# Pieces gathered between the stages and features two row blocks behind, in a four-layer graph network on one core

## The chip, the cores and the metric

The kernel runs on 1 NeuronCore of one Trainium2 chip. What counts is the time of the program on the device, in microseconds (us); lower is better. TensorE multiplies matrices, VectorE and ScalarE work on tiles element by element, GpSimd (POOL in the profile) does small work and issues the indirect DMAs, SyncE (SP) issues plain DMAs. The engines run at the same time and wait for one another by semaphores.

## The reference

There are 2048 nodes with 64 features `x` and a sparse weighted adjacency `adj` (2048 x 2048, some four entries per row beside the diagonal). Four graph layers follow each other, each with a residual and a layer norm. The first one is the costly one:

```python
S = A * dinv[:, None] * dinv[None, :]         # dinv = 1 / sqrt(row sums)
P = I + t[0] * S + t[1] * (S @ S)             # t = sigmoid(theta)
S = P * dinv2[:, None] * dinv2[None, :]       # dinv2 from P's row sums
S = S * mask_of_the_4_largest_per_row(S)
x = layernorm(x + (S @ x) @ W0.T + b0)        # layer 0
x = layernorm(x + 1 - 0.1 * x - 0.01 * sum(x * (A @ x), 1))   # layer 1
x = layernorm(x + l2_normalise(relu([x, (A @ x + x) / deg] @ W2 + b2)))
x = layernorm(x + (A @ x) @ W3)               # layer 3
```

## The kernel before

The 2048 rows are 16 row blocks of 128. The kernel has three stages.

**First stage (0 to about 135 us).** SyncE loads `adj` block by block; each block is scaled and split in two f16 parts (high and low), stored to DRAM as `r_pairs` (8 KB per row), and turned by TensorE, so that the whole matrix stays on the chip as `at`. Beside it TensorE lists, for each row block, the nodes with an entry in it (`lists`), and a few vectors are computed. This goes on until about 170 us.

**Middle stage (about 163 to 433 us).** For each row block the product of two steps is needed, block row by matrix. As the row block is sparse, only the listed rows are fetched. A row block consists of `units` (here one) of UNIT = 4 listed blocks of 128 rows. For unit v:

- GpSimd copies the unit's numbers out of `lists` (`pick`, L489), and for each of four slots b gathers the piece of `adjT` that is the left operand (`listed_f`, 64 KB, L498) and the rows of `r_pairs` that are the right operand (`slots`, 1 MB, L507). It waits for `listed_ready` before the first and for `slot_used[b]` (slot 3: `tile_ready`) before the second, that is, until the unit before has used them.
- SyncE loads the row block's own part (`own_l` and 1 MB into the fifth slot, L409 and L410) after `own_used`.
- ScalarE splits the high part of each piece (L658), VectorE the low part (L922).
- TensorE multiplies the own part (12 matmuls of 512 columns over four banks, as soon as each bank is evacuated) and the four slots (48 matmuls, L1171 to L1173), then signals `tile_ready`. After row block i it sums features: `aggregate(i - LAG)`, 48 matmuls of 64 columns, for the next layer, once `x1_ready` says that these features are there. LAG is 2.
- VectorE: `scale_row` multiplies the four banks by `g_bc` into `row` (L968) and frees them; `select` finds the 8 largest of each row and their places (L977, L978); `finish` (L995 to L1007) takes the four gathered feature rows, weighs and sums them, norms them (ScalarE takes the root, L671), and writes `x1` and its pair.
- GpSimd gathers the four feature rows of each node from `xw` (`gather_best`, four indirect DMAs, L521).

Before the change the order on VectorE in unit v is: split pieces (v+1, 0) and (v+1, 1); scale_row(v); split (v+1, 2) and (v+1, 3); select(v); finish(v-1); hand_over(v), two small copies that free `next_best` and `next_idx`. ScalarE splits the four pieces of v+1 and then takes the root for v-1. GpSimd's loop runs two units per turn: gather_unit(v), pick(v+1), gather_best(v-2). The order of each engine is fixed in the program; an engine never passes an instruction that waits.

**Between the stages** GpSimd waits for the lists, for all stores of `r_pairs` and `own_pairs`, reads the number of units, and gathers units 0 and 1 as far as their slots are free, while TensorE does the second of two vector products and VectorE makes the last lists.

**Last stage (433 us to the end).** Three more layers on what is in the chip's memory, with sums over `at`.

Of the kernel before, what the change touches and what calls it, by code (L numbers as in the profile page):

```python
# [32 lines left out]
P = 128  # L33
# [49 lines left out]
def graph_layers(nc, xT, x, adj, adjT, tables, theta, w0T, b0, w2, b2, w3, xw_dram, r_dram, own_dram, out):  # L83
# [12 lines left out]
    LAG = 2  # L96
# [8 lines left out]
    with ExitStack() as ctx:  # L105
# [23 lines left out]
        picks = [sb(f"picks{h}", [SLOT, UNIT, 2], U32) for h in range(2)]  # L129
        more_units = sb("more_units", [P, 1], U32)  # L130
# [61 lines left out]
        sum_out = at[:, HI, :, bass.ts(KB - 1, P)]  # L192
        own_in, own_t, own_f = [listed_f[:, h, :] for h in range(2)], listed_f[:, 2, :], listed_f[:, 3, :]
# [70 lines left out]
        picked = sem("picked")  # L264
        ident_ready = sem("ident_ready")
# [38 lines left out]
        idx_ready = sem("idx_ready")  # L304
        rows_gathered = sem("rows_gathered")
        last_gathered = sem("last_gathered")
        x1_ready = sem("x1_ready")
# [48 lines left out]
        def _(sp):  # L356
# [49 lines left out]
            sp.dma_start(own, r_dram[0:P, :]).then_inc(own_loaded, 16)  # L406
            with sp.Fori(1, KB) as i:
# [15 lines left out]
        def _(pool):  # L423
# [57 lines left out]
            more = unit_count(pool)  # L481
            units, total = more + 1, more * KB + KB

            def pick(v, h):

                i = v // units
                i = i if isinstance(i, int) else i.with_bounds(min_val=0, max_val=KB)
                slot0 = i * KB + (v % units) * UNIT
                nc.gpsimd.tensor_copy(picks[h][:, :, :], lists[:, bass.ds(slot0, UNIT), :]).then_inc(picked, 1)  # L489

            def gather_unit(v, h):

                first = isinstance(v, int) and v == 0
                wait_apart(pool, picked, v + 1)
                for b in range(UNIT):
                    if not first:
                        wait_apart(pool, listed_ready, v * UNIT + (b + 1 - UNIT))
                    pool.indirect_dma_start(  # L498
                        out=listed_f[0:SLOT, b, :], out_offset=None, in_=adjT,
                        in_offset=bass.IndirectOffsetOnAxis(ap=picks[h][:, b, 0:1], axis=0),  # L500
# [12 lines left out]
            def gather_best(v, last=False):  # L513

                if last:
                    wait_apart(pool, row_used, v + 1)
                else:
                    wait_apart(pool, idx_ready, v + 1)
# [921 lines left out]
```

## Time and profile before

| | |
|---|---|
| median of 3 runs | 520.87 us (515.11 to 523.41) |
| the profiled execution's own time | 521.45 us |
| its span in the trace | 519.1 us |
| mean granted TensorE clock | 0.952 |
| busy: TensorE (PE) | 418.1 us, 81% |
| busy: VectorE (DVE) | 346.2 us, 67% |
| busy: GpSimd (POOL) | 284.4 us, 55% |
| busy: ScalarE (ACT) | 153.9 us, 30% |
| DMA | 118.60 MB, mean 228 GB/s |

How to read it: the span is what the trace covers; the time of the execution is a little longer. A share of busy time is a mean over stages. TensorE's matmuls overlap in the records, so the distance between two starts says more than the duration of one (a matmul of 512 columns is shown as 379 ns, and the next starts 216 ns later). "Idle before" in brackets is the time for which an engine had nothing before an instruction, with what released it; "issue" means that it waited for nothing the profile shows. PEclk 1.00 is 2.4 GHz, and 1.2 GHz is the lower level.

### The profile page before, as it was taken

Reading aid. Unit: us, or ns where it says so; the run is one execution under the profiler, and the core shown is the slowest. Engines: PE = TensorE matmul, PEld = TensorE weight load, DVE = VectorE, ACT = ScalarE, POOL = GpSimd, SP = SyncE. Lnnn points to the kernel's source line nnn. Section 1 sums busy time; section 2 is a strip of 40 time slices with the busy share of each in tenths; the row PEclk is TensorE's granted clock in tenths of the full one; section 3 lists DMA queues with packets and bytes.
Section 4 is the critical chain, followed back from the end, with each engine's and each line's share of the span. In section 5 each row is a group of like instructions: output and inputs, shape, how many; then the busy total and the mean of one; then the engine's idle time right before and its main releaser. Section 6 shows DMA issues by size and latency. Waiting matters only on the chain.

```text
span 519.1 us, 14079 instructions
## 1 busy us (share of the span) xinstructions
PE 418.1 (81%) x5494; PEld 288.8 (56%) x5494; DVE 346.2 (67%) x822; ACT 153.9 (30%) x259; POOL 284.4 (55%) x349
## 2 busy tenths in 40 slices
PE   0885777878787999899999999899879924896991
PEld 0774776878785544445454444444445413795991
DVE  1544888879866167767876766876757776446736
ACT  4695977677344210111111011110110000111113
POOL 1545776766470457777777767777766250321000
PEclk9999999999999999999999999999989965798896
DMA  7979999884570698989988897888878100000001
GB/s 272 257 246 305 343 322 308 284 300 185 181 280 9 254 348 316 322 306 371 356 292 300 311 370 283 343 317 307 302 280 324 61 18 5 7 3 3 4 4 40
DMA packets 34486, 118.60 MB, mean 228 GB/s; under 512 B 13008, under 2 KB 19280, under 8 KB 21456
## 3 DMA queue, kind: packets, MB, share of 16 engines
q1 hardware_dynamic: 21120, 56.04, 32.2%
q0 software_dynamic: 13312, 61.75, 32.0%
q8 instruction: 44, 0.72, 0.5%
q14 instruction: 10, 0.08, 0.0%
HBM read 110.56 MB, written 18.87 MB: 249 GB/s over the span
## 4 chain that ended last, share of the span: by engine, by line
PE 25%; DMA 22%; DVE 20%; issue 14%; POOL 8%; ACT 7%; SPq 2%; DVEq 1%; POOLq 0%; ACTq 0%
PE bank L1171 7%; DMA listed_f<-adjT,picks 6%; PE bank L1173 6%; PE bank L1172 6%; DMA slots<-adj 5%; DMA row<-adj 4%; POOL slots L507 4%; DVE slots L770 4%; DMA gathered<-xw,gather_idx 4%; ACT slots L597 3%; DVE next_best L977 2%; POOL gathered L521 2%; DMA r_pairs<-slots 2%; PE bank L1370 2%; DVE stats L952 1%
## 5 line engine op out<-in xcount | busy, mean ns | idle before, releaser
L1171 PE MATMUL bank<-slots,listed 128*128 128x512 f16 x256 | 97.0, 379 | 0.0
L1172 PE MATMUL bank<-slots,listed 128*128 128x512 f16 x256 | 97.0, 379 | 0.0
L1173 PE MATMUL bank<-slots,listed 128*128 128x512 f16 x256 | 97.0, 379 | 0.0
L1229 PE MATMUL bank<-ident,slots 128*128 128x128 f16 x512 | 60.0, 311 | 39.8 <-ACT slots L597 39.4
L507 POOL DMA_INDIRECT slots<-r_pairs,picks x64 | 64.4, 1006 | 41.2 <-PE bank L1173 22.4
L1229 PEld LDWEIGHTS bank<-ident,slots 128*128 128x128 f16 x512 | 52.1, 145 | 43.5 <-ACT slots L597 28.6
L498 POOL DMA_INDIRECT listed_f<-adjT,picks x64 | 62.4, 975 | 23.5 <-issue 15.5
L521 POOL DMA_INDIRECT gathered<-xw,gather_idx x60 | 57.3, 955 | 26.2 <-issue 14.7
L658 ACT ACTIVATE listed<-listed_f,t_scaled 128x128 f16<-128x128 f32 x64 | 25.0, 400 | 104.8 <-DMA listed_f<-adjT,picks 101.6
L922 DVE SCALAR_TENSOR_TENSOR listed<-listed_f,t_scaled,listed 128x128 f16<-128x128 f32 x64 | 21.3, 350 | 47.3 <-ACT listed L658 43.5
L1171 PE MATMUL bank<-slots,at 128*128 128x64 f16 x512 | 50.2, 198 | 3.2 <-DVE slots L1092 3.2
L1172 PE MATMUL bank<-slots,at 128*128 128x64 f16 x512 | 50.2, 198 | 0.0
L1173 PE MATMUL bank<-slots,at 128*128 128x64 f16 x512 | 50.1, 198 | 0.0
L1171 PEld LDWEIGHTS bank<-slots,at 128*128 128x128 f16 x512 | 47.3, 101 | 4.6 <-DVE slots L1092 4.6
L1171 PE MATMUL bank<-x_mem,at 128*128 128x64 f16 x256 | 27.3, 202 | 26.7 <-DVE x_mem L1007 26.6
L1172 PEld LDWEIGHTS bank<-slots,at 128*128 128x128 f16 x512 | 47.2, 101 | 0.5
L1173 PEld LDWEIGHTS bank<-slots,at 128*128 128x128 f16 x512 | 47.2, 101 | 0.0
L1171 PEld LDWEIGHTS bank<-x_mem,at 128*128 128x128 f16 x256 | 24.3, 103 | 32.9 <-DVE x_mem L1007 32.6
L671 ACT ACTIVATE sd<-moments,eps_s 128x1 f32<-128x1 f32 x16 | 4.7, 294 | 125.5 <-DVE moments L955 125.5
L1173 PEld LDWEIGHTS bank<-slots,listed 128*128 128x128 f16 x256 | 25.1, 98 | 30.2
L1172 PEld LDWEIGHTS bank<-slots,listed 128*128 128x128 f16 x256 | 25.1, 98 | 30.1
L1171 PEld LDWEIGHTS bank<-slots,listed 128*128 128x128 f16 x256 | 25.1, 98 | 30.1
(201 smaller groups left out, 989.7 us busy)
## 6 DMA issues: line engine op xcount, KB each, us to landing
r_pairs<-slots SPq DMA_DIRECT2D x16, 1024.0 KB, 9.7
slots<-r_pairs SPq DMA_DIRECT2D x16, 1024.0 KB
slots<-adj SPq DMA_DIRECT2D x10, 1024.0 KB, 8.9
row<-adj SPq DMA_DIRECT2D x6, 1024.0 KB, 7.2
listed_f<-adjT SPq DMA_DIRECT2D x16, 64.0 KB, 9.4
own_pairs<-listed SPq DMA_DIRECT2D x16, 64.0 KB, 9.2
own_l<-own_pairs SPq DMA_DIRECT2D x16, 64.0 KB
listed_f<-adjT,picks POOLq DMA_INDIRECT x64, 3.7
```

The costliest lines, as they stand in the source:

```text
L498: pool.indirect_dma_start(out=listed_f[0:SLOT, b, :], out_offset=None, in_=adjT, in_offset=bass.IndirectOffsetOnAxis(ap=picks[h][:, b, 0:1 ...
L507: pool.indirect_dma_start(out=slots[0:SLOT, b].rearrange("p u n -> p (u n)"), out_offset=None, in_=r_dram, in_offset=bass.IndirectOffsetOn ...
L521: pool.indirect_dma_start(out=into[:, s, :], out_offset=None, in_=xw_dram, in_offset=bass.IndirectOffsetOnAxis(ap=idx[:, s:s + 1], axis=0) ...
L597: nc.scalar.activation(nat[u][:, HI, :], rows[u], ACT.Copy, scale=c_row[:, r:r + 1]) \
L658: nc.scalar.activation(listed[0:SLOT, b, HI, :], listed_f[0:SLOT, b, :], ACT.Copy, scale=t1_scaled[:, 0:1]) \
L770: nc.vector.scalar_tensor_tensor(nat[u][:, LO, :], rows[u], c_row[:, r:r + 1], nat[u][:, HI, :], ALU.mult, ALU.subtract).then_inc(lo_ready, 1)
L922: nc.vector.scalar_tensor_tensor(listed[0:SLOT, b, LO, :], listed_f[0:SLOT, b, :], t1_scaled[:, 0:1], listed[0:SLOT, b, HI, :], ALU.mult, ...
L977: step.link_apart(nc.vector.max(next_best[:, :], row[:, :]))
L1171: nc.tensor.matmul(acc, lhs_hi, rhs_hi, start=start, stop=False, skip_group_check=skip)
L1172: nc.tensor.matmul(acc, lhs_hi, rhs_lo, start=False, stop=False, skip_group_check=skip)
L1173: return nc.tensor.matmul(acc, lhs_lo, rhs_hi, start=False, stop=stop, skip_group_check=skip)
L1229: ins = nc.tensor.transpose(banks[t][:, :].bitcast(F16)[:, bass.ts(k, P)], nat[u][:, part, bass.ts(h * KB // 2 + k, P)], ident16[:, :])
```

## The change

Four things are done.

1. The pieces of units 2 to 5 (the third to the sixth unit) are gathered by GpSimd ahead of the middle stage into the tile `row`, which is free there. SyncE stores each unit's four pieces to a DRAM array `staged_dram` (256 KB each), before it starts on the loop of own rows. ScalarE's queue loads them from there into `listed_f`, four DMAs per unit, once the pieces of the unit before are split. GpSimd then issues only rows and features for these units. The first pieces are gathered before the waits for the stores; ScalarE waits for `own_stored` instead. VectorE waits for all four `staged_stored` before unit 0, as it writes `row`.
2. `finish` goes two row blocks behind, and stands between the split of slot 1 and `scale_row`. `best` and `best_idx` have two buffers, so the handover goes away; `gathered_used` says that the gathered rows are used. ScalarE takes the root between the splits of slots 1 and 2.
3. VectorE's loop runs two units per turn, and the first three units stand ahead of it.
4. `LAG` goes from 2 to 13: `aggregate(i - 13)` after row block i, so 13 of the 16 sums come after the last row block.

```diff
-    LAG = 2
+    LAG = 13
+    STAGED = range(2, 6)
...
+        staged_picks = sb("staged_picks", [SLOT, len(STAGED), UNIT, 2], U32)
...
-        best = sb("best", [P, 8], F32)
-        next_best = sb("next_best", [P, 8], F32)
-        next_idx = sb("next_idx", [P, 8], U32)
-        gather_idx = sb("gather_idx", [P, TOP], U32)
+        best = sb("best", [P, 2, 8], F32)
+        best_idx = sb("best_idx", [P, 2, 8], U32)
...
+        staged_f = row[:, :].rearrange("p (s b c) -> p s b c", b=UNIT, c=P)
...
@@ block.sync, ahead of the loop over own rows
+            for s in range(len(STAGED)):
+                sp.wait_ge(staged_gathered[s], 16 * UNIT)
+                sp.dma_start(staged_dram[s * P:s * P + P, :], row[:, s * UNIT * P:(s + 1) * UNIT * P]) \
+                    .then_inc(staged_stored[s], 16)
             with sp.Fori(1, KB) as i:
                 sp.wait_ge(own_used, i)
...
@@ block.gpsimd
+            def gather_piece(v, b, idx):
+                if not (isinstance(v, int) and v == 0):
+                    wait_apart(pool, listed_ready, v * UNIT + (b + 1 - UNIT))
+                pool.indirect_dma_start(out=listed_f[0:SLOT, b, :], ...).then_inc(listed_loaded[b], 16)
+            def gather_rows(v, b, idx):
+                if not (isinstance(v, int) and v == 0):
+                    if b < UNIT - 1:
+                        wait_apart(pool, slot_used[b], v)
+                    else:
+                        wait_apart(pool, tile_ready, v * CH)
+                pool.indirect_dma_start(out=slots[0:SLOT, b]..., ...).then_inc(r_loaded[b], 16)
             def gather_unit(v, h):
                 wait_apart(pool, picked, v + 1)
                 for b in range(UNIT):
+                    gather_piece(v, b, picks[h])
+                    gather_rows(v, b, picks[h])
+            def stage(v):
+                s = STAGED.index(v)
+                nc.gpsimd.tensor_copy(staged_picks[:, s], lists[:, bass.ds(slots_of(v), UNIT), :]).then_inc(picked, 1)
+                pool.wait_ge(picked, s + 2 + (v == STAGED[-1]))
+                for b in range(UNIT):
+                    pool.indirect_dma_start(
+                        out=staged_f[0:SLOT, s, b, :], ...).then_inc(staged_gathered[s], 16)
+            def gather_best(v, h, last=False):
+                wait_apart(pool, row_used, v + 1)
+                if not last:
+                    wait_apart(pool, gathered_used, v + 1)
...
             pool.wait_ge(lists_ready, 1)
+            pick(0, 0)
+            pool.wait_ge(picked, 1)
+            for b in range(UNIT):
+                gather_piece(0, b, picks[0])
             pool.wait_ge(slots_zeroed, 1)
             pool.wait_ge(xw_stored, 16)
             for u in range(DEPTH):
                 pool.wait_ge(r_stored[u], 16 * turns[u])
-            for h in range(2):
-                pool.wait_ge(own_stored[h], 16 * KB // 2)
             pool.wait_ge(tp_ready[3], KB)
-            pick(0, 0)
-            gather_unit(0, 0)
-            pick(1, 1)
-            gather_unit(1, 1)
+            for b in range(UNIT):
+                gather_rows(0, b, picks[0])
+            more = unit_count(pool)
+            units, total = more + 1, more * KB + KB
+            stage(STAGED[0])
+            stage(STAGED[1])
+            stage(STAGED[2])
+            pick(1, 1)
+            pool.wait_ge(picked, 5)
+            for b in range(UNIT):
+                gather_piece(1, b, picks[1])
+            stage(STAGED[3])
+            for b in range(UNIT):
+                gather_rows(1, b, picks[1])
             pool.wait_ge(lists_ready, 2)
-            pick(2, 0)
-            with pool.Fori(1, units * (KB // 2)) as pair:
+            for v in STAGED:
+                for b in range(UNIT):
+                    gather_rows(v, b, staged_picks[:, STAGED.index(v)])
+                gather_best(v - 2, v % 2)
+            pick(STAGED[-1] + 1, 0)
+            with pool.Fori(STAGED[-1] // 2 + 1, units * (KB // 2)) as pair:
                 for h in range(2):
                     v = pair * 2 + h
                     gather_unit(v, h)
                     pick(v + 1, 1 - h)
-                    gather_best(v - 2)
+                    gather_best(v - 2, h)
...
@@ block.scalar
-            def unit(v, after_first=True):
+            def unit(v):
                 for b in range(UNIT):
+                    if b == UNIT // 2 and not (isinstance(v, int) and v < 2):
+                        deviation0(v - 2)
                     split_listed(v + 1, b)
-                if after_first:
-                    deviation0(v - 1)
+                if isinstance(v, int) and v + 2 in STAGED:
+                    load_staged(v + 2)
...
+            def load_staged(v):
+                s = STAGED.index(v)
+                act.wait_ge(staged_stored[s], 16)
+                act.wait_ge(listed_ready, v * UNIT)
+                for b in range(UNIT):
+                    act.dma_start(listed_f[:, b, :], staged_dram[s * P:s * P + P, b * P:b * P + P]) \
+                        .then_inc(staged_loaded[b], 16)
...
@@ block.vector
-            def hand_over(v):
-                dve.wait_ge(row_used, v + 1)
-                step.done(nc.vector.tensor_copy(best[:, :], next_best[:, :]))
-                nc.vector.tensor_copy(gather_idx[:, :], next_idx[:, 0:TOP]).then_inc(idx_ready, 1)
...
-            def unit(v, after_first=True):
+            def unit(v, h):
+                first = isinstance(v, int) and v == 0
                 for b in range(UNIT // 2):
                     split_listed(v + 1, b)
+                if not (isinstance(v, int) and v < 2):
+                    finish(v - 2, h)
+                if not first:
+                    dve.wait_ge(row_used, v)
                 scale_row(v)
                 for b in range(UNIT // 2, UNIT):
                     split_listed(v + 1, b)
                 step.settle_apart()
-                select(v)
-                if after_first:
-                    finish(v - 1)
-                hand_over(v)
+                select(v, h)
             dve.wait_ge(g_ready, CH)
-            unit(0, after_first=False)
-            with dve.Fori(1, more * KB + (KB - 1)) as v:
-                step.enter(v - 1, 10)
-                unit(v)
-                step.leave(more * KB + (KB - 2))
+            for s in range(len(STAGED)):
+                dve.wait_ge(staged_stored[s], 16)
+            unit(0, 0)
+            unit(1, 1)
+            unit(2, 0)
+            with dve.Fori(2, units * (KB // 2)) as pair:
+                step.enter(pair - 2, 16)
+                unit(pair * 2 - 1, 1)
+                unit(pair * 2, 0)
+                step.leave(units * (KB // 2) - 2)
+            finish(more * KB + (KB - 3), 1)
```

## Rows read from the trace of the kernel before

**Rows 1.** The page, the chain of work that ended last, by engine

```profile
PE 25%; DMA 22%; DVE 20%; issue 14%; POOL 8%; ACT 7%; SPq 2%; DVEq 1%; POOLq 0%; ACTq 0%
```

**Rows 2.** Busy time by stretch, engines' busy us (instructions), granted clock, DMA share, GB/s

```profile
354.00:369.00 15.00, 13.18 (x103) 6.52 (x102) 10.85 (x21) 1.89 (x5) 11.49 (x14) 1.00 0.88 319
```

**Rows 3.** Timeline of GpSimd, unit 9: start us, duration us, instruction, idle before

```profile
293.71 0.94 POOL L498 DMA_INDIRECT listed_f<-adjT,picks  x1 [0.30 <-issue]
294.95 1.00 POOL L507 DMA_INDIRECT slots<-r_pairs,picks  x1 [0.30 <-issue]
...
309.05 0.94 POOL L498 DMA_INDIRECT listed_f<-adjT,picks  x1 [0.30 <-issue]
```

**Rows 4.** Timelines of TensorE, GpSimd and VectorE between the starts of units 1 and 2

```profile
181.38 0.39 PE L1171 MATMUL bank<-slots,own_l 128*128 128x512 f16 x1 [0.19 <-DVE row L968]
...
183.98 0.38 PE L1171 MATMUL bank<-slots,listed 128*128 128x512 f16 x1
...
187.59 1.00 POOL L507 DMA_INDIRECT slots<-r_pairs,picks  x1 [2.50 <-PE bank L1173]
188.90 0.94 POOL L498 DMA_INDIRECT listed_f<-adjT,picks  x1 [0.31 <-issue]
...
193.82 0.35 DVE L922 SCALAR_TENSOR_TENSOR listed<-listed_f,t_scaled,listed 128x128 f16<-128x128 f32 x1 [2.40 <-ACT listed L658]
194.09 1.28 DVE L968 TENSOR_TENSOR row<-bank,g_bc 128x512 f32<-128x512 f32 x2
...
194.83 0.39 PE L1171 MATMUL bank<-slots,own_l 128*128 128x512 f16 x1 [0.33 <-DVE row L968]
```

**Rows 5.** Timeline of VectorE, first and last instruction of one finish

```profile
313.10 0.41 DVE L995 TENSOR_TENSOR gathered<-gathered,best 128x256 f32<-128x256 f32 x1
...
316.67 0.22 DVE L1007 SCALAR_TENSOR_TENSOR x_mem<-x_mem  x1
```

**Rows 6.** A last feature gather and its use; DMA issues with median us to landing

```profile
200.50 0.94 POOL L521 DMA_INDIRECT gathered<-xw,gather_idx  x1 [0.30 <-PE bank L1173]
...
205.57 0.44 DVE L995 TENSOR_TENSOR gathered<-gathered,best 128x256 f32<-128x256 f32 x1 [0.96 <-DMA gathered<-xw,gather_idx]
...
listed_f<-adjT,picks POOLq DMA_INDIRECT x64, 3.7
...
g_bc<-xw,next_idx POOLq DMA_INDIRECT x4, 2.3
```

**Rows 7.** Timeline of TensorE, starts of units 6 and 15, and the sum ahead of 15

```profile
257.67 0.39 PE L1171 MATMUL bank<-slots,own_l 128*128 128x512 f16 x1
...
399.61 0.19 PE L1171 MATMUL bank<-x_mem,at 128*128 128x64 f16 x1
...
401.01 0.38 PE L1171 MATMUL bank<-slots,own_l 128*128 128x512 f16 x1
```

**Rows 8.** TensorE after two waits for features, and GpSimd in the unit behind

```profile
365.29 0.20 PE L1171 MATMUL bank<-x_mem,at 128*128 128x64 f16 x1 [1.64 <-DVE x_mem L1007]
...
383.64 0.20 PE L1171 MATMUL bank<-x_mem,at 128*128 128x64 f16 x1 [3.48 <-DVE x_mem L1007]
...
385.91 0.61 PE L1171 MATMUL bank<-slots,own_l 128*128 128x512 f16 x1
...
387.52 0.38 PE L1172 MATMUL bank<-slots,own_l 128*128 128x512 f16 x1
...
392.86 1.00 POOL L507 DMA_INDIRECT slots<-r_pairs,picks  x1 [2.34 <-PE bank L1173]
```

**Rows 9.** GpSimd and SyncE between the stages; the page's loads of the first stage

```profile
141.30 0.19 POOL L489 COPY picks<-lists 128x8 uint32<-128x8 uint32 x1 [5.56 <-issue]
...
169.72 0.34 SPq L410 DMA_DIRECT2D slots<-r_pairs  x1
174.22 1.01 POOL L507 DMA_INDIRECT slots<-r_pairs,picks  x1 [15.73 <-PE bank L1173]
...
row<-adj SPq DMA_DIRECT2D x6, 1024.0 KB, 7.2
```

More of the change, by code:

```diff
@@ L264, in graph_layers @@
         picked = sem("picked")
+        staged_gathered = [sem(f"staged_gathered{v}") for v in STAGED]
+        staged_loaded = [sem(f"staged_loaded{b}") for b in range(UNIT)]
+        staged_stored = [sem(f"staged_stored{v}") for v in STAGED]
         ident_ready = sem("ident_ready")
@@ L479, in _, with slots_of, pick @@
                 .then_inc(slots_zeroed, 1)
-            more = unit_count(pool)
-            units, total = more + 1, more * KB + KB
-            def pick(v, h):
+            def slots_of(v):
+                if isinstance(v, int) and v == 0:
+                    return 0
                 i = v // units
                 i = i if isinstance(i, int) else i.with_bounds(min_val=0, max_val=KB)
-                slot0 = i * KB + (v % units) * UNIT
+                return i * KB + (v % units) * UNIT
+            def pick(v, h):
+                slot0 = slots_of(v)
@@ L513, in gather_best @@
[L513 to L518, printed above, removed]
[L519 removed]
+                    gather_piece(v, b, picks[h])
[5 more added lines that the diff above has]
+                for b in range(UNIT):
+                    pool.indirect_dma_start(
+                        out=staged_f[0:SLOT, s, b, :], out_offset=None, in_=adjT,
+                        in_offset=bass.IndirectOffsetOnAxis(ap=staged_picks[:, s, b, 0:1], axis=0),
+                    ).then_inc(staged_gathered[s], 16)
@@ L672, in deviation0 @@
                     .then_inc(sd_ready, 1)
+            for h in range(2):
+                act.wait_ge(own_stored[h], 16 * KB // 2)
             for b in range(UNIT):
@@ L682, in _ @@
                 nc.scalar.mul(g_bc[:, bass.ts(q, CW)], G_BANKS[q][:, :], 1.0 / V_SCALE).then_inc(g_ready, 1)
-            unit(0, after_first=False)
-            with act.Fori(1, more * KB + (KB - 1)) as v:
+            def load_staged(v):
[5 more added lines that the diff above has]
+                        .then_inc(staged_loaded[b], 16)
+            for v in range(STAGED[-1]):
                 unit(v)
+            with act.Fori(STAGED[-1], more * KB + (KB - 1)) as v:
+                unit(v)
+            deviation0(more * KB + (KB - 3))
             deviation0(more * KB + (KB - 2))
@@ L1039, in _ @@
             step.settle_apart()
-            select(total - 1)
-            finish(more * KB + (KB - 2))
-            finish(more * KB + (KB - 1), gathered_last, next_best)
+            select(total - 1, 1)
+            finish(more * KB + (KB - 2), 0)
+            finish(more * KB + (KB - 1), 1, gathered_last, last_gathered, last_used)
             step = Steps(dve, late_step)
```

68 lines of the change are left out of this document (32 added, 36 removed).

## The prediction

> Units are counted from 0 here: unit v is row block v (each row block has one unit in this run, since there are 16 own products and 64 listed blocks), and the staged units are v = 2 to 5.
>
> **What bounds the kernel now.** I read the page first, then the chain of waits, then the engines' timelines of one unit, then the two places where the rhythm breaks. By the page's shares no engine is full, and the chain that ended last is spread over TensorE, DMA, VectorE and issue time [rows 1]. The timeline says more. From 186 to 384 us GpSimd issues indirect DMAs with nothing but the fixed 0.3 us between them: piece, rows, four times over, a pick, four feature gathers, then the next unit. From piece (9,0) to piece (10,0) that is 309.05 - 293.71 = 15.34 us [rows 3]. TensorE's own work is shorter: 12 matmuls take 183.98 - 181.38 = 2.60 us, so the 60 of a unit take 12.95, and 48 feature matmuls 1.40. DMA would allow about 13.2 us (share 0.88 of a 15 us stretch, [rows 2]). So the middle stage runs at GpSimd's issue rate, 15.34 us, plus a few hiccups: from S6 to S15 (S is the start of a unit's own product) it is 401.01 - 257.67 = 143.34, or 15.93 a unit [rows 7].
>
> A second loop lies just under that rate, and I rest the forecast on it. It is seen bare between units 1 and 2 [rows 4]: own product starts at 181.38; block 0 done, GpSimd may overwrite slot 0 at 187.59 (6.21 us later); the piece for slot 1 stands behind these rows in its program and starts 1.31 later; it lands, ScalarE and VectorE split it, and the row product follows at 194.09 (5.19 later), since VectorE takes the pieces of slots 0 and 1 before it scales the row; the first bank is free and the next own product starts at 194.83 (0.74). 6.21 + 1.31 + 5.19 + 0.74 = 13.45 us, the whole distance of the two units.
>
> **The change, part by part.**
>
> *VectorE's order.* Before, finish(v-1) came after select(v). Now finish(v-2) stands between the split of slot 1 and scale_row(v), that is, inside that loop. It takes 316.67 + 0.22 - 313.10 = 3.8 us [rows 5], 3.9 with the gap to the next instruction. The handover (two copies, 0.3 us) goes, outside of the loop. The loop becomes 13.45 + 3.9 = 17.35 us, more than GpSimd's 15.34, so it decides in every unit whose pieces GpSimd gathers itself (v = 6 to 15): GpSimd then waits some 2 us per unit for slot 0. Bounds: the 5.19 us were had with the DMA engines nearly full; at 17 us a unit their share falls to about 0.76. On idle DMA engines, at the end of the kernel, a gather lands after 2.3 us, against a median of 3.7 for the pieces [rows 6]; that is 1.4 less, and no reason allows more, as 1 MB of rows stands ahead here too: 15.95 to 17.35, and as much as 0.6 above, since pieces differ. I take 17.35, the row it is nearest to. Nine distances S6 to S15: 156.2 against 143.3, +12.8 (bounds 0 to +18).
>
> *Staging between the stages.* GpSimd gathers the first pieces right behind its memset, which ended at 141.30 - 5.56 = 135.7, instead of behind the pick at 141.3 [rows 9]: 4 x 1.25, then rows 4 x 1.31 to about 146.4, the unit count 1.2. Three staged groups (0.9 + 4 x 1.25 each) end near 165, the pieces of unit 1 near 171, the fourth group near 177. That is 16 gathers and 4 picks in time in which GpSimd waited (15.73 us before 174.22), so it costs nothing there; unit 0 starts as before, because vectors and TensorE set it. But SyncE now waits for the fourth group, stores it, and only then serves own_used: the 1 MB row of unit 1, issued at 169.72 before [rows 9], goes at about 180.8 (177 + 2.4 landing + store and issues), beside the 4 MB of unit 1's rows. A 1 MB load took 7.2 us in the first stage [rows 9] and can't take under 2.9 at the engines' 319 / 0.88 = 362 GB/s [rows 2]; I take 6.2, nearer to the row: S1 = 187.0 against 181.38, +5.6 (bounds +2 to +9). VectorE's wait for the four stores ends near 183 and is covered by this. TensorE stands idle 6 us ahead of S1 and comes back at the lower clock: +1.7 (below), S2 = 202.1 against 194.83.
>
> *Units 2 to 5.* Without their pieces GpSimd issues 8 gathers, 10.2 us a unit, and it is no bound. The loads by ScalarE's queue (4 per unit, some 0.35 us each, on an engine at 30%) have 5 us of room before they are needed. The next wait in line is the features': rows of slot 3 wait for the end of unit v-1 (12.95 + 1.0 for the handoff), then 1.31 + 3 x 1.25 to the last feature gather, 205.57 - 200.50 = 5.07 to its use [rows 6], 3.9 for finish, 0.74: 28.7 us for two units, 14.35 each against 15.7 before. So S3 = 217.4, S4 = 230.8; unit 5's last rows at S4 + 13.95 = 244.8, features and pick 6.7, piece 0 1.25: slot 0 of unit 6 is issued at 252.8, and 1.31 + 5.19 + 3.9 + 0.74 later S6 = 263.9 against 257.67: +6.2. What staging wins back (5 us in four units) is less than what it loses at S1 and S2.
>
> *Sums over the list, 13 blocks behind.* Takes 1.40 us per unit and TensorE's waits for features out of the middle stage, where TensorE has time to spare; nothing by itself. In the tail 11 of the 13 late blocks (15.4 us) run inside the 19 us in which the last unit is selected, gathered and normed. If that cover were gone they'd cost 15. The last block's sum comes behind them on a warm engine, 1.40 us instead of 2.27 at the lower clock [rows 7, 8]: -0.9. finish(13) ahead of the last row: 0, it ends as the last banks do.
>
> *Clock.* Ahead of 383.64 TensorE was idle 3.48 us; after it the 48 feature matmuls took 2.27 us against 1.40 in the unit behind, and the own product's first four took 1.61 us against 0.86, 1.2 GHz instead of 2.4, until about 387.2: some 3.5 us at half speed, 1.7 us lost [rows 7, 8]. A gap of 1.64 us left the granted clock at 1.00 [rows 2, 8]. In the new loop it is idle 17.35 - 12.95 = 4.4 us in each unit, ahead of the own product, and half speed there prolongs the loop itself. One row shows the fall, so I take it in a third of nine units: +5.1 (bounds 0 and +15.3). The Trainium skill (TensorE: Matmul & The Clock Gate, "HAM oscillation — how this bites in real kernels") has it that waits for data repeated in every tile bring the slow clock back in every tile. By that rule the sum would be 10.2 higher.
>
> **Sum.** Against the profiled execution's own 521.45 us (0.6 above the median): +6.2 + 12.8 + 5.1 - 0.9 = +23.2, so 544.65, rounded to 545. At the low bounds of loop and clock 521.45 + 6.2 + 0 - 0.9 = 527; at the high ones about 562.
>
> **Rivals.**
>
> *Cold in every unit (slower still).* Every gap of 4.4 us brings 1.2 GHz: 545 + 10 = 555. For it: 3.48 us were enough once. Against: the two blocks summed inside the last units cut their gaps. By the page's rule this case would be the likely one.
>
> *Finish is covered (no change).* If the slot 1 piece is there much earlier than 5.19 us, or a late S1 is made up, units 6 to 15 run at GpSimd's 15.34 again: 263.9 + 9 x 15.34 = 402.0 against 401.01, and 0.9 less at the end: 521.5. Against it: when unit 14 started 3.5 us late in the old kernel, GpSimd did wait 2.34 us for slot 0 [rows 8], so there is no reserve in the loop.
>
> *Staging pays (faster).* Its place is the start of unit 1: if the own row lands before 181.4 and the features reach VectorE before the banks are full, S6 = 194.8 + 4 x 13.5 = 248.8, and at 15.34 a unit S15 = 386.9, 14 us earlier: 506. It decides if finish fits in the time in which VectorE waits for the banks: the last unit's banks are complete 11 to 13 us after S, and slot 1's piece is split only 6.21 + 1.31 + 5.19 = 12.7 after S. It does not fit for looped pieces, and GpSimd would have to be ahead of the slots, which it can't be.
>
> **Numbers.** Forecast 0.40, cold in every unit 0.28, covered 0.20, faster 0.12. The runs shown spread over 1.6%, so 2% (510.5 to 531.3) is what can be told from no change. Slower by over 2%: all of the cold case, most of the forecast: 0.66. Within: the covered case and the forecast's low bound: 0.22. Faster: 0.12. The range leaves out the faster case and a little above: 518 to 562. The likeliest case alone spans 527 to 555.
>
> **What would show it.** Right: VectorE's finish directly ahead of the row product, row products some 17 us apart in units 6 to 15 and 14.4 in 2 to 5; GpSimd's rows for slot 0 waiting about 2 us for TensorE in each unit, where it never waited; TensorE's idle time named "row product" instead of "features", 4 us a unit, with a granted clock under 1.00 in stretches after 264; SyncE's second own row issued near 181. Wrong: if the pieces are split under 4 us after the rows of slot 0 are issued, the loop is no bound; if the own row is issued by 172, S1 is not late; if the distance is over 19, the clock is lost in every unit.

## The result, and the profile after

The changed kernel takes **570.06 us** (median of 4 runs, 564.5 to 572.26) beside 519.8 us for the kernel before: a ratio of 1.098, 95% interval 1.093 to 1.104. The forecast was 545 us, in a range of 518 to 562. The sign and the loop that was named are there; the size is not. A ratio is formed from the faster runs of each kernel alone (those within 1.5% of its fastest), so it can differ a little from that of the medians beside it.

The profiled execution took 571.26 us, with a span of 569.5 us and a mean granted clock of 0.802. The chain that ended last, by engine, from its page; it answers to [rows 1], and TensorE's share is up by 11 points:

```profile
PE 36%; DMA 23%; DVE 18%; issue 9%; ACT 7%; POOL 4%; SPq 2%; DVEq 1%; POOLq 0%; ACTq 0%
```

Two groups of instructions of the same page (busy us, mean ns of one | idle us before them, and what ended most of it):

```profile
L519 POOL DMA_INDIRECT slots<-r_pairs,picks x48 | 48.8, 1017 | 61.4 <-PE bank L1238 37.8
L1236 PE MATMUL bank<-slots,own_l 128*128 128x512 f16 x64 | 35.5, 555 | 55.7 <-DVE row L1032 48.3
```

GpSimd now stands idle 61.4 us in all before it gathers rows, more than half of it put down to TensorE, and TensorE waits for VectorE's row product before its own products. In units 6 to 14 GpSimd waits 3.2 to 5.4 us for slot 0, where about 2 were forecast. The mean of 555 ns for a matmul that takes 380 at the full clock is the first sign of the rest: own products run at the lower clock more often than not.

One whole turn of the new loop, unit 9 to unit 10, first TensorE (start us, duration us, instruction, idle before):

```profile
329.20 0.39 PE L1236 MATMUL bank<-slots,own_l 128*128 128x512 f16 x1 [4.24 <-DVE row L1032]
...
330.29 0.61 PE L1238 MATMUL bank<-slots,own_l 128*128 128x512 f16 x1
...
333.68 0.40 PE L1237 MATMUL bank<-slots,listed 128*128 128x512 f16 x1
...
343.63 0.38 PE L1238 MATMUL bank<-slots,listed 128*128 128x512 f16 x1
348.90 0.61 PE L1236 MATMUL bank<-slots,own_l 128*128 128x512 f16 x1 [4.89 <-DVE row L1032]
...
354.00 0.48 PE L1236 MATMUL bank<-slots,listed 128*128 128x512 f16 x1
```

and the other engines of the same turn, GpSimd, ScalarE and VectorE:

```profile
337.49 1.01 POOL L519 DMA_INDIRECT slots<-r_pairs,picks  x1 [4.33 <-DVE listed L986]
338.81 0.94 POOL L507 DMA_INDIRECT listed_f<-adjT,picks  x1 [0.30 <-issue]
343.45 0.40 ACT L707 ACTIVATE listed<-listed_f,t_scaled 128x128 f16<-128x128 f32 x1 [6.68 <-DMA listed_f<-adjT,picks]
343.88 0.36 DVE L986 SCALAR_TENSOR_TENSOR listed<-listed_f,t_scaled,listed 128x128 f16<-128x128 f32 x1 [6.74 <-ACT listed L707]
344.16 0.41 DVE L1050 TENSOR_TENSOR gathered<-gathered,best 128x256 f32<-128x256 f32 x1
...
348.02 0.23 DVE L1063 SCALAR_TENSOR_TENSOR x_mem<-x_mem  x1
348.16 2.48 DVE L1032 TENSOR_TENSOR row<-bank,g_bc 128x512 f32<-128x512 f32 x4
```

It reads as the loop of [rows 4] with finish in it. Own product at 329.20; slot 0 free and its rows issued at 337.49 (8.29 us later, against 6.21 before); the piece of slot 1 issued 1.32 later; split, and finish started, at 344.16 (5.35, against 5.19 forecast); row product at 348.16 (4.00, against 3.9); own product at 348.90 (0.74). The sum is 19.70 us against a forecast of 17.35. One term differs by much: the 2.08 us before slot 0 is free. TensorE ran at half speed from 330.29 to 333.7, and its own product took 4.48 us instead of 2.60. (The profile names VectorE's split as what ended the wait at 337.49; in the program these rows wait for `slot_used[0]`, which TensorE signals, and the piece of slot 0 that waits for a split had been issued 5.3 us before.) After the next gap, of 4.89 us, half speed starts at once and lasts until 354.0: 5.1 us for 12 matmuls that take 2.6.

The windows of unit 7 and of the stretch from unit 6 to unit 15 (start:end, length, busy us of PE, PEld, DVE, ACT and POOL, then granted clock, DMA share, GB/s) answer to [rows 2]:

```profile
290.00:310.50 20.50, 16.03 (x60) 6.45 (x60) 11.51 (x23) 1.79 (x5) 12.02 (x14) 0.83 0.67 242
270.00:450.00 180.00, 143.02 (x636) 60.48 (x636) 99.31 (x187) 16.33 (x45) 105.79 (x117) 0.85 0.69 248
```

The kernel before, from unit 6 to unit 15:

```profile
257.67:401.01 143.34, 133.02 (x973) 66.00 (x974) 101.83 (x208) 16.89 (x45) 106.03 (x118) 0.99 0.85 312
```

The clock is down from 0.99 to 0.85 over this stretch, the DMA share from 0.85 to 0.69. No engine is full there: it is a chain of waits.

The start of the stage, SyncE, TensorE and GpSimd:

```profile
160.39 17.33 SPq L414 DMA_DIRECT2D staged_pieces<-row  x3
178.08 0.36 SPq L418 DMA_DIRECT2D own_l<-own_pairs  x1
178.63 0.68 SPq L419 DMA_DIRECT2D slots<-r_pairs  x1
...
189.30 0.61 PE L1236 MATMUL bank<-slots,own_l 128*128 128x512 f16 x1 [6.67 <-DMA slots<-r_pairs]
...
197.69 0.99 POOL L519 DMA_INDIRECT slots<-r_pairs,staged_picks  x1 [13.25 <-PE bank L1238]
```

The own row of unit 1 is issued at 178.63 (169.72 in [rows 9]) and S1 is 189.30 instead of 181.38.

Where the 50.4 us of span went, from the starts of the own products:

| stretch | before | after | difference |
|---|---|---|---|
| S0 | 163.69 | 165.67 | +2.0 |
| S0 to S1 | 17.69 | 23.63 | +5.9 |
| S1 to S6 | 76.29 | 80.90 | +4.6 |
| S6 to S15 (nine distances) | 143.34 | 181.43 | +38.1 |
| S15 to the last features of the first layer | 31.9 | 31.1 | -0.8 |
| the rest | 86.2 | 86.8 | +0.6 |

Two things are folded into the +38.1. The work of a unit (own product's start to the end of its last matmul) is 12.95 us at the full clock; in units 6 to 14 it was 15.7, 15.9, 14.3, 14.7, 15.6, 15.9, 15.6, 15.8 and 15.4, that is 22.3 us more than 9 x 12.95. The other 15.8 us are the loop: 17.7 a unit with the clock's loss taken out.

### The profile page after: what moved, and what is told of

Same layout as the page of the kernel before. It is cut to its first block, busy times and chain, and to the rows that moved or that the text cites. A ratio compares the mean times of both kernels' runs of the same rounds, so it can differ in the third digit from the quotient of the medians.

```text
span 569.5 us, 13947 instructions
## 1 busy us (share of the span) xinstructions
PE 435.1 (76%) x5494; PEld 287.5 (50%) x5494; DVE 345.0 (61%) x792; ACT 152.6 (27%) x259; POOL 284.9 (50%) x349
## 4 chain that ended last, share of the span: by engine, by line
PE 36%; DMA 23%; DVE 18%; issue 9%; ACT 7%; POOL 4%; SPq 2%; DVEq 1%; POOLq 0%; ACTq 0%
PE bank L1236 11%; PE bank L1237 10%; PE bank L1238 10%; DMA listed_f<-adjT,picks 8%; DMA slots<-adj 6%; DVE slots L834 3%; DMA row<-adj 3%; ACT slots L642 3%; DMA gathered<-xw,best_idx 2%; POOL slots L519 2%; DMA slots<-r_pairs 2%; DVE row L1032 2%; DMA r_pairs<-slots 2%; PE bank L1435 1%; DVE y L1052 1%
## 5 line engine op out<-in xcount | busy, mean ns | idle before, releaser
L1294 PE MATMUL bank<-ident,slots 128*128 128x128 f16 x512 | 56.8, 300 | 44.2 <-ACT slots L642 42.0
L519 POOL DMA_INDIRECT slots<-r_pairs,picks x48 | 48.8, 1017 | 61.4 <-PE bank L1238 37.8
L1236 PE MATMUL bank<-slots,own_l 128*128 128x512 f16 x64 | 35.5, 555 | 55.7 <-DVE row L1032 48.3
L1294 PEld LDWEIGHTS bank<-ident,slots 128*128 128x128 f16 x512 | 49.3, 140 | 48.0 <-ACT slots L642 31.5
L550 POOL DMA_INDIRECT gathered<-xw,best_idx x60 | 57.1, 951 | 24.2 <-issue 16.6
L1236 PE MATMUL bank<-slots,at 128*128 128x64 f16 x512 | 51.3, 199 | 3.2 <-DVE slots L1157 3.2
L507 POOL DMA_INDIRECT listed_f<-adjT,picks x48 | 46.0, 959 | 15.2 <-issue 11.3
L1237 PE MATMUL bank<-slots,at 128*128 128x64 f16 x512 | 51.3, 199 | 0.0
L1238 PE MATMUL bank<-slots,at 128*128 128x64 f16 x512 | 51.2, 199 | 0.0
L1236 PEld LDWEIGHTS bank<-slots,own_l 128*128 128x128 f16 x64 | 8.1, 126 | 74.1 <-DVE row L1032 58.7
L1032 DVE TENSOR_TENSOR row<-bank,g_bc 128x512 f32<-128x512 f32 x60 | 37.3, 683 | 2.5 <-PE bank L1238 2.5
```

What stands on the lines that cost most here:

```text
L507: pool.indirect_dma_start(out=listed_f[0:SLOT, b, :], out_offset=None, in_=adjT, in_offset=bass.IndirectOffsetOnAxis(ap=idx[:, b, 0:1], ax ...
L519: pool.indirect_dma_start(out=slots[0:SLOT, b].rearrange("p u n -> p (u n)"), out_offset=None, in_=r_dram, in_offset=bass.IndirectOffsetOn ...
L550: pool.indirect_dma_start(out=into[:, s, :], out_offset=None, in_=xw_dram, in_offset=bass.IndirectOffsetOnAxis(ap=idx[:, s:s + 1], axis=0) ...
L1032: nc.vector.tensor_tensor(row[:, bass.ts(c, CW)], banks[c][:, :], g_bc[:, bass.ts(c, CW)], ALU.mult).then_inc(tile_evac, 1)
L1236: nc.tensor.matmul(acc, lhs_hi, rhs_hi, start=start, stop=False, skip_group_check=skip)
L1237: nc.tensor.matmul(acc, lhs_hi, rhs_lo, start=False, stop=False, skip_group_check=skip)
```

## The experiments

All were run beside the kernel before, and each ratio is against it. Line numbers of the edits are left out; A is the changed kernel, B the kernel before. Two theories stood against each other for most of them. **T**: finish inside the loop sets 17.35 us a unit, and the gaps that it makes cost the clock in every unit. **R**: something else does, the staging or its traffic, the late sums, or longer landing times.

### 1. A with VectorE's and ScalarE's old order

```diff
 # VectorE, unit(v)
-                if not (isinstance(v, int) and v < 2):
-                    finish(v - 2, h)
...
                 select(v, h)
+                if not first:
+                    finish(v - 1, 1 - h)
 # ScalarE, unit(v): the root of v - 1 behind the four splits
```

> The changed kernel with the order of VectorE put back alone: finish(v-1) after select(v), the root for v-1 after ScalarE's four splits. Staging, late sums and the two buffers stay, and no handover is needed. Theory A (the loop slot 0 free, piece of slot 1, finish, row product, own product sets the pace of units 6 to 15): these units come back to 15.3 to 15.9 us each instead of 20.2, the own product's gap shrinks to under 2 us and the clock stays up; S1 stays late at 189, units 2 to 5 take about 15.9, as finish(v-1) waits for its gathers; S15 near 410, time 525 to 535 against 570. Rival B (staging, its DRAM traffic or the late own row is to blame): the time stays above 555. Rival C (the late sums leave TensorE with gaps that cool it, whatever the order): own products still start at the lower clock in most units, time 540 to 555.

Measured: 542.88 us (539.97 to 548.83), ratio 1.038 (1.028 to 1.047), above the 525 to 535 expected; the reason follows. S6 to S15 fell from 181.4 to 140.9 us, 15.65 a unit, and GpSimd issues without a wait again. Two rows of its timeline (the second is the same gather one unit later) and the window of the stage:

```profile
305.02 0.94 POOL L507 DMA_INDIRECT listed_f<-adjT,picks  x1 [0.30 <-issue]
...
320.56 0.94 POOL L507 DMA_INDIRECT listed_f<-adjT,picks  x1 [0.30 <-issue]
...
282.60:423.50 140.90, 125.66 (x636) 56.10 (x636) 100.90 (x190) 17.02 (x45) 107.22 (x119) 0.96 0.87 319
```

The distance is 15.54 us, against 15.34 in [rows 3], with a clock of 0.96 and a DMA share of 0.87. So the order alone made the loss of the middle stage. What is left over lies before S6, which came at 282.64: in this version ScalarE's loads of the staged pieces stood behind the root, which now waits for finish. That is a fault of the experiment, and shows what a queue on a waiting engine costs:

```profile
220.44 0.29 ACT L722 ACTIVATE sd<-moments,eps_s 128x1 f32<-128x1 f32 x1 [12.32 <-DVE moments L1018]
220.50 1.96 ACTq L742 DMA_DIRECT2D listed_f<-staged_pieces  x4
227.55 0.91 ACT L707 ACTIVATE listed<-listed_f,t_scaled 128x128 f16<-128x128 f32 x2 [6.81 <-DMA listed_f<-staged_pieces]
```

ScalarE stood 12.32 us at the root, and in this turn the pieces were used 7 us after their issue. Experiments 9 and 10 have the loads ahead of the root.

### 2. B with the new order alone

```diff
 # against A
-    LAG = 13
+    LAG = 2
-            for s in range(len(STAGED)):        # no staging: SyncE's stores, stage(), load_staged(),
-                sp.wait_ge(staged_gathered[s], 16 * UNIT)   # VectorE's waits for the stores are all out
...
+            gather_unit(0, 0)
+            pick(1, 1)
+            gather_unit(1, 1)
```

> The kernel before with the order of VectorE and ScalarE of the changed one alone (finish(v-2) ahead of scale_row(v), two buffers instead of the handover, two units per turn); no staging, sums 2 blocks behind. Theory A: every unit from 3 on is in the loop, 17.4 us each if the clock holds and up to 20 if it does not; thirteen distances of 1.5 to 4 us more than 15.9: 540 to 575. TensorE has the feature sum (1.4 us) to do in the gap, so it may keep its clock oftener than in the changed kernel. Rival B: no loop, 515 to 525.

Measured: 576.42 us (574.9 to 579.96), ratio 1.106 (1.097 to 1.115), just above the range expected. With no staging and no late sums the whole loss is there, and 6 us more; from unit 2 on a unit takes 20.2 us. The extra has a place. VectorE and TensorE between the starts of units 11 and 12 (357.16 and 377.76):

```profile
371.08 0.35 DVE L962 SCALAR_TENSOR_TENSOR listed<-listed_f,t_scaled,listed 128x128 f16<-128x128 f32 x1 [6.12 <-ACT listed L685]
...
375.07 2.47 DVE L1008 TENSOR_TENSOR row<-bank,g_bc 128x512 f32<-128x512 f32 x4
...
375.21 0.23 PE L1210 MATMUL bank<-x_mem,at 128*128 128x64 f16 x1 [3.38 <-DVE x_mem L1039]
...
377.76 0.61 PE L1210 MATMUL bank<-slots,own_l 128*128 128x512 f16 x1
```

With LAG 2 TensorE's 48 sums wait for finish too, and take 377.76 - 375.21 = 2.55 us at the lower clock, right in the loop. So the late sums of the change were worth something after all, but only against the damage of its new order: they took this term out.

### 3. B with the late sums alone

```diff
-    LAG = 2
+    LAG = 13
```

> The kernel before with LAG = 13 alone. Theory: GpSimd sets 15.34 us per unit, TensorE has time to spare, the sums fit behind the last unit: nothing but the wait of 3.5 us in one unit goes, 514 to 521 against 521. Rival (the late sums leave gaps that bring 1.2 GHz): own products start at the lower clock, over 530.

Measured: 520.4 us (515.62 to 526.86, 10 runs), ratio 1.003 (0.999 to 1.008). In the old order they are worth nothing, as the prediction had it.

### 4. A, with 12 matmuls to fill the gap

```diff
+                if i == 1:
+                    pe.wait_ge(g_ready, CH)
+                if 1 <= i < KB - 1:
+                    for _ in range(12):
+                        nc.tensor.matmul(banks[7][:, :], ident16[:, :], at[:, HI, 0, 0:CW],
+                                         start=True, stop=True, skip_group_check=True)
```

> The changed kernel with 12 more matmuls of 512 columns on constant data into a spare bank after each of the units 1 to 14 (2.6 us of work that nothing reads), inside the gap of 4.2 us ahead of the own product. If the clock is what took the loop from 17.35 to 20.2 us: own products start at 2.4 GHz, units 6 to 15 take 17.3 to 17.8 us, time 545 to 552. If the loop is 20.2 us by its waits alone: time unchanged at 570, with the clock up. If the added matmuls hold the own product up: over 575.

Measured: 558.51 us (553.94 to 561.29), ratio 1.069 (1.059 to 1.078). 2.6 us more work per unit in a kernel that is bound by a chain made it 12 us faster. S6 to S15 took 165.2 us. The work of a unit was 12.95 in six of units 6 to 15 and 14.7 in four: the clock still fell in those, and this and a later S6 (277.6) are why the 545 to 552 expected were not reached.

### 5. A, with 18 such matmuls

> The changed kernel with 18 matmuls of 512 columns (3.9 us at full clock) into an unused bank after each of units 1 to 14, instead of 12. If the whole excess over the loop of 17.35 us is the clock, every own product now starts at full clock, the work of a unit is 12.95 us in all of them, and S6 to S15 is 9 x 17.35 = 156, against 165 with 12 such matmuls and 181 in the changed kernel; the time is near 548. Rival: part of the excess is something else in the loop (landing times that grow with the traffic), then the work is 12.95 but the distances stay at 18.3, and the time at 558. At a lower clock the added matmuls themselves take 7.8 us and may prolong units: then no better than 558 either, with works of 14 to 16.

Measured: 559.91 us (557.93 to 561.48), ratio 1.077 (1.072 to 1.082). The windows from unit 6 to unit 12, and of one turn:

```profile
278.50:384.30 105.80, 102.01 (x468) 45.09 (x468) 66.59 (x127) 10.75 (x30) 69.62 (x75) 1.00 0.75 275
...
349.00:367.00 18.00, 17.05 (x79) 7.57 (x80) 11.68 (x24) 1.79 (x5) 11.98 (x14) 1.00 0.75 275
```

The granted clock is 1.00 through six units, and the six take 384.32 - 278.46 = 105.86 us, 17.64 each: this is the bare loop, at a forecast of 17.35. The last three distances were 20.5, 19.9 and 18.2. In the first of them the piece of slot 1 was late, with the clock at full:

```profile
392.37 0.94 POOL L507 DMA_INDIRECT listed_f<-adjT,picks  x1 [0.30 <-PE bank L1238]
...
399.63 0.40 ACT L707 ACTIVATE listed<-listed_f,t_scaled 128x128 f16<-128x128 f32 x1 [4.75 <-DMA listed_f<-adjT,picks]
```

7.3 us from issue to use, where it was 4.6 in the turn shown of the changed kernel. So neither theory of this run is whole. The clock's share is 181.4 - 164.5 = 16.9 us by the two traces as they stand, 22 by the works of the changed kernel. The rival has a part as well: the last three units took 1.9 us more each, by later landings and, in one, 1.7 us of lower clock. The time is not below the one with 12, since the fillers also lengthen units 1 to 5 (S6 at 278.5, 8 later than in the changed kernel, 2 of them there at S1 already).

### 6. A, pieces gathered ahead of the rows

```diff
                 for b in range(UNIT):
                     gather_piece(v, b, picks[h])
+                for b in range(UNIT):
                     gather_rows(v, b, picks[h])
```

> The changed kernel with GpSimd's order changed in its loop: the four pieces of a unit, then its four rows. The piece of slot 1 no longer stands behind the wait for slot 0. Theory A: with finish still ahead of the row product the loop is cut, since the piece is there when slot 1 is free, 8.6 us after S; row product at 13 to 14 after S; GpSimd's 15.34 us is the bound again in units 6 to 15 and the clock stays up: S15 near 408, time 525 to 532. If the 64 KB pieces are late for another reason (DMA engines full, ScalarE or VectorE behind): 550 or more.

Measured: 538.75 us (534.36 to 540.38), ratio 1.034 (1.027 to 1.041), where 525 to 532 were expected. The same eight instructions in another order took 31 us off. The piece of slot 1 no longer stands behind the rows that wait for slot 0, so the loop of the prediction is cut, and S6 to S15 took 148.7 us, 16.5 a unit, with finish still in its new place. That is strong evidence that the loop was what it was said to be.

It isn't free of finish, though: with finish out of the way, in experiment 1, the same stretch took 140.9. The pieces now stand behind the features and the rows of slot 3, and those wait for the end of the unit before. GpSimd, VectorE and TensorE, behind the end of unit 6 at 283.98:

```profile
284.99 0.99 POOL L519 DMA_INDIRECT slots<-r_pairs,picks  x1 [1.60 <-PE bank L1239]
...
292.71 0.95 POOL L507 DMA_INDIRECT listed_f<-adjT,picks  x1 [0.30 <-issue]
...
297.62 0.42 DVE L1051 TENSOR_TENSOR gathered<-gathered,best 128x256 f32<-128x256 f32 x1
...
302.08 0.39 PE L1237 MATMUL bank<-slots,own_l 128*128 128x512 f16 x1 [1.01 <-DVE row L1033]
```

This is a second loop, over two units: end of unit 6, rows of slot 3 (1.01 later), features and the pieces of slots 0 and 1 (7.72), split, and finish started (4.91), row product (3.72), own product of unit 8 (0.74). With the 15.7 us of unit 6's work it is 33.8 us, 16.9 a unit. GpSimd waited about 1.0 to 1.6 us for slot 3 in six of the nine units; in experiment 1 it waited for it in none.

### 7. The same, with 12 filler matmuls

> The changed kernel with the four pieces of a unit gathered ahead of its four rows, and 12 matmuls of 512 columns into an unused bank after each of units 1 to 14. Without the matmuls S6 to S15 was 148.7 (16.5 a unit) with works of 13 to 15.9. If the rest there is the clock (1.0 us a unit of work over 12.95) and GpSimd's issue of 15.34 us is the bound below it, S6 to S15 falls to 140 to 143 and the time from 539 to about 531. Rival: the added matmuls take the 2.4 us of slack that this order has, and where a clock is low they delay the next product: no gain, 539 or more.

Measured: 535.09 us (533.11 to 537.77), ratio 1.03 (1.026 to 1.034). S6 to S15 took 148.1 us, no less than without them, although all works were 12.95:

```profile
287.80:402.60 114.80, 111.01 (x551) 50.05 (x552) 79.04 (x150) 11.45 (x35) 83.91 (x93) 1.00 0.87 310
```

The works were 8.7 us shorter in sum, and yet the stretch is no shorter. It doesn't show that the clock's loss is free in this order: the step from slot 3's rows to the own product two units on took 18.7 us on average, against 17.7 in experiment 6, so something else took what the clock gave back. The trace doesn't say what; ahead of unit 8 the piece of slot 1 was used 5.8 us after its issue, against some 4 in experiment 6. The rival of the expectation, that the added matmuls take the slack, isn't excluded. The few us of the whole time are near what runs differ by.

### 8. A, own row of unit 1 ahead of the fourth staged store

```diff
             for s in range(len(STAGED)):
+                if s == len(STAGED) - 1:
+                    sp.wait_ge(own_used, 1)
+                    sp.dma_start(own_lhs, own_dram[P:2 * P, :]).then_inc(own_loaded, 16)
+                    sp.dma_start(own, r_dram[P:2 * P, :]).then_inc(own_loaded, 16)
                 sp.wait_ge(staged_gathered[s], 16 * UNIT)
```

> The changed kernel with one move in SyncE's program: the own part and 1 MB row of unit 1 are loaded before it waits for the fourth staged group, not behind its store. If this wait makes unit 1 late: the second own row is issued near 171 instead of 178.6, S1 falls from 189.3 to 182.5 to 185 (then VectorE's wait for the fourth store is next), all later starts move with it, time 5 to 8 us under the changed kernel's 570. If unit 1 waits for the fourth store through VectorE, or for its rows, S1 stays above 187 and the time at 570.

Measured: 568.07 us (562.36 to 571.18), ratio 1.09 (1.079 to 1.101); not told from the changed kernel, where 5 to 8 us less were expected. SyncE, VectorE and TensorE:

```profile
169.83 0.49 SPq L416 DMA_DIRECT2D slots<-r_pairs  x1
...
185.09 0.61 DVE L990 SCALAR_TENSOR_TENSOR listed<-listed_f,t_scaled,listed 128x128 f16<-128x128 f32 x2 [17.41 <-DMA staged_pieces<-row]
...
186.36 0.61 PE L1240 MATMUL bank<-slots,own_l 128*128 128x512 f16 x1 [7.25 <-DVE row L1036]
```

The own row goes 8.8 us earlier, but S1 only 2.9 (186.36). VectorE's wait for the stores, which the prediction took as covered, ends at 185.09 and is next in line: one cause with two arms, both behind the fourth staged group.

### 9 and 10. Old order: the staging alone, and staging, late sums and early own row together

Both have ScalarE's loads ahead of the root. Experiment 9 is number 1 with LAG 2, experiment 10 is number 1 with number 8.

> Staging alone: VectorE's order as before (finish(v-1) after select(v), root after ScalarE's splits and after its loads of staged pieces), two buffers, LAG = 2. S1 at 189 to 193 as in the changed kernel (+8 to +11). Units 2 to 5: features one block behind are gathered only behind the rows of slot 3, so about 15.9 us each, no gain; from unit 6 on GpSimd's 15.34 plus hiccups. Time 528 to 536. If staging pays in the staged units (14 us each): 522 to 526.

> The changed kernel (late sums, staging) with the old order of VectorE, ScalarE's loads ahead of its root, and SyncE's own row of unit 1 ahead of the fourth staged group. Theory A: both of the delays that were found are gone; S1 at 183 to 186, units 2 to 5 near 15.9, units 6 to 15 near 15.5; time 519 to 527, no gain over the kernel before, since GpSimd still issues 12 gathers in each of ten units. Below 515 would say that staging pays once the order is right; over 535 that something else in staging costs.

Measured: 527.47 us (523.7 to 535.08), ratio 1.015 (1.007 to 1.022), and 523.53 us (518.68 to 528.37, 10 runs), ratio 1.006 (1.001 to 1.01). Staging costs a little by its late unit 1 (193.1 in experiment 9, 187.3 in 10) and wins nothing in units 2 to 5 (S2 to S6 63.5 and 62.1 us, 62.8 in the kernel before). Everything of the change but the order of finish, with SyncE mended, is 0.6% slower than the kernel before.

### 11. Pieces first and own row early, in the new order

> The changed kernel with the four pieces of a unit gathered ahead of its rows, and SyncE loading the own row of unit 1 ahead of its wait for the fourth staged group. The early own row alone gave 2 us; if units 2 to 5 are bound by the features and GpSimd's issue afterwards, the 2 to 3 us stay: 536, slower than before still, by 3%. Rival: a unit 1 that starts sooner only meets the same waits: 539.

Measured: 530.28 us (524.32 to 533.75), ratio 1.013 (1.007 to 1.019). It is the best with finish in its new place, 8 us under experiment 6 where 3 were expected. Its trace shows where they are at least in part: S1 lay at 186.6, 3.3 us earlier than in experiment 6, and as TensorE had stood idle for 1.11 us ahead of it and not for 8.52, unit 1 ran at the full clock (work 13.0 against 15.6); S6 came 8.0 us earlier. What became of it in the units after isn't settled. S0 was at 168.1 here, later than in any other version, and S1 was 186.6 all the same (186.4 in experiment 8): S0 doesn't set it, the stores do. No version run beats the kernel before.

## Why the prediction missed

**Right.** The loop and its place: slot 0's rows, slot 1's piece behind them, finish, row product. Four of the five stretches of its sum came out within 0.2 us in the turn shown (the fifth holds the clock), and at the full clock it took 17.64 us against 17.35. GpSimd waits for slot 0 in each unit. In the old order the late sums are worth nothing. The tail: -0.2 in all, forecast -0.9. S1 was forecast at 187.0 and came at 189.3, by other sizes that in part cancelled: SyncE issued the own row at 178.6, not 180.8, and it took 10.7 us to the own product, not 6.2. That it came so near is partly luck, as in the six other versions with this start S1 lay between 189.9 and 193.3.

**The step that failed: the clock.** The sum took the lower clock in a third of nine units at 1.7 us, +5.1. It came in all nine, at 2.5 us on average, +22.3. The prediction had named a distance over 19 us as the sign of this, and it was 20.2. Both factors were too small:

- How often. The prediction weighed one gap of 3.48 us that brought the fall against hopes that other gaps would not. Nothing in [rows 7, 8] speaks for a third: the one gap near that length had brought it, and the new gaps were all to be longer (4.03 to 4.93 us in the trace of after, ahead of units 6 to 14). The rule of the Trainium skill that the prediction weighed (TensorE: Matmul & The Clock Gate, "HAM oscillation — how this bites in real kernels") has the slow clock back in "Every single K-tile" of such a loop; the nine works over 14 us agree.
- How much. The price of 1.7 us was read after one gap of 3.48 us, with some 3.5 us at half speed. In the nine units the loss was 1.3 to 3.0 us, and half speed lasted 5.1 us after 348.90, for instance. What sets it isn't shown: a gap of 4.07 us was followed by a loss of 3.0, two of 4.24 by 1.3 and 1.7. The late sums may have a part. In experiment 2, with LAG 2, the sums stand first behind the gap; there units 6 to 14 lost 8.3 us in their works and 6.4 in the sums ahead of them, 14.7 in all, and units 6 and 13 lost nothing behind gaps of 3.63 us. If so, two parts of the change that the prediction costed apart are coupled; the gaps differ between the two runs as well.

The slow stretch lies ahead of slot 0's release, and so in the loop. With the clock kept up in experiment 5, 16.9 us came back; the missing 5.4 are about what its last three units took beyond the others. The rival "cold in every unit" (555 us) had the frequency right, but with the same 1.7 us.

**Smaller terms.** The loop was +15.8 instead of +12.8: 17.7 us a unit against 17.35, and 17.64 in experiment 5. The trace of the one turn has it in the landing and in finish, 0.1 to 0.2 us each. S6 was +12.5 instead of +6.2: 2.3 of the excess are S1; some 3.4 are units 3 and 5, whose works were 14.7 and 14.6, the clock again. Over the forecast of +23.2 these are +17.2 for the clock in units 6 to 14, +3.0 for the loop, +6.3 for S6 and +0.7 for the tail: 50.4.

Two readings of the prediction are a little off, and change nothing: its high bounds add up to 560, not 562 (521.45 + 6.2 + 18 + 15.3 - 0.9), and GpSimd did wait 2.0 us once in the kernel before, ahead of 312.01.

**The rivals.** "Finish is covered" falls with GpSimd's waits for slot 0 and the 20.2 us a unit. "Staging pays" falls with experiment 9: S1 came late, and units 2 to 5 of the changed kernel took 15.0 to 16.0 us (19.4 for the last), where 14.35 was forecast.

**Left open.** Why the 64 KB pieces of slot 1 take between 4.3 and 7.3 us from issue to use, what decides the clock after gaps of 2 to 3.7 us and how long it stays low (below), what kept experiment 7 at 148.1 us, and the 8 us of experiment 11. A second buffer for the gathered features, which would let finish stand behind the row product at two blocks' distance, wasn't tried.

## What to carry to other kernels

Before an operation is moved, trace the loops over several engines in which its new place lies, back to the same instruction one turn later, and add them up: an engine at 61% can set the pace by 3.9 us of work that stands in front of the wrong wait. Then ask what the gap that it opens does to TensorE's clock, in every turn and not in some, and whether the slow stretch lies inside the loop; if it does, it lengthens every turn. And where a loop can't be shortened, look for an in-order queue that closes it: taking the small gathers ahead of the blocked large ones gave back 31 of 50 us. Then add up the loop that is next: here it went over two units and still held the moved operation.

## What was not expected of the hardware

- Gaps of 4.03 to 4.93 us before the own product were followed by 1.2 GHz in each of nine units, at once in eight of them and 1.1 us after the restart in unit 9; it lasted about 3 to 6 us (5.1 in the rows of unit 10, 3.4 in those of unit 9). Shorter gaps don't sort as neatly: 2.92 us ahead of unit 3 and 2.16 ahead of unit 5 were followed by works of 14.7 and 14.6, 3.50 ahead of unit 15 by one of 13.0. In experiment 6 it was 14.7 behind 2.12 us (unit 7) and 13.0 behind 3.61 (unit 12). Filled with 18 matmuls of no use they left the clock at 1.00 for 105.8 us; 12 such matmuls made the kernel 12 us faster.
- A piece of 64 KB took longer under traffic than on idle engines, whichever queue issued it. By the page of the changed kernel the median from issue to landing was 4.7 us for GpSimd's indirect gathers and 4.0 for the same pieces loaded by ScalarE's queue; on idle engines, at the kernel's end, a gather of features took 2.7. Single ones were used up to 7 us after their issue (experiments 1 and 5).
